# The opening of an attention block with routed gate: x tile by tile, a second load queue, two splits moved

**Trace summary.** How to read it: one execution, slowest core, us unless ns; L and a number is a source line. 1 busy time by engine, 2 the same in 40 slices (tenths; PEclk the granted TensorE clock), 3 DMA queues, 4 the chain that set the end, 5 groups by cost and what they waited for, 6 DMA issues and landing times.

```text
span 189.7 us, 2170 instructions; the slowest of 8 cores (188.1 to 189.7 us)
## 1 busy us (share of the span) xinstructions
PE 179.9 (95%) x828; PEld 148.3 (78%) x828; DVE 122.4 (65%) x218; ACT 68.9 (36%) x116; POOL 52.2 (28%) x43
## 2 busy tenths in 40 slices
PE   6599799969999999999999999999999999999993
PEld 5477588758888888888887888888888888888892
DVE  1578998579312176427778788999543999951341
ACT  3425854333234312213351767743320495000000
POOL 1454924930000000083330265420000099400000
PEclk9879999999999999999999999999999999999999
DMA  4999710000000000049992000392000101021111
GB/s 81 324 305 309 262 53 3 0 0 0 3 0 2 0 0 0 3 118 184 239 246 97 3 0 0 60 301 81 5 0 0 55 0 55 5 111 55 55 55 55
DMA packets 7434, 14.84 MB, mean 78 GB/s; under 512 B 1408, under 2 KB 1920, under 8 KB 7296
## 3 DMA queue, kind: packets, MB, share of 16 engines
q1 hardware_dynamic: 6272, 10.52, 17.6%
q0 software_dynamic: 1152, 4.19, 8.9%
HBM read 12.61 MB, written 2.10 MB: 78 GB/s over the span
## 4 chain that ended last, share of the span: by engine, by line
PE 85%; DVE 7%; DMA 4%; POOL 1%; SPq 1%; ACT 1%; issue 0%
PE ps L717 56%; PE ps L827 23%; DMA xn<-x 4%; DVE xn L476 3%; PE ps L787 2%; DVE h_lo L455 2%; DVE st L465 1%; PE ps L729 1%; POOL rstd L302 1%; PE ps L742 1%; PE ps L802 1%; PE ps L809 0%; PE ps L795 0%; ACT h L376 0%; ACT h_hi L355 0%
## 5 line engine op out<-in xcount | busy, mean ns | idle before, releaser
L827 PE MATMUL ps<-V_hi,PT_hi 128*128 128x512 f32 (+1 forms) x72 | 26.6, 370 | 0.0
L827 PE MATMUL ps<-V_hi,PT_lo 128*128 128x512 f32 (+1 forms) x72 | 26.4, 366 | 0.0
L827 PE MATMUL ps<-V_lo,PT_hi 128*128 128x512 f32 (+1 forms) x72 | 26.3, 366 | 0.0
L717 PE MATMUL ps<-yT_hi,xnT_hi 128*128 128x512 f32 x64 | 25.0, 390 | 0.0
L717 PE MATMUL ps<-yT_hi,xnT_lo 128*128 128x512 f32 x64 | 24.9, 389 | 0.0
L717 PE MATMUL ps<-yT_lo,xnT_hi 128*128 128x512 f32 x64 | 24.9, 389 | 0.0
L327 POOL DMA_INDIRECT rows<-expert_table,expert x8 | 8.6, 1081 | 50.0 <-DVE expert L550 41.1
L340 POOL TENSOR_TENSOR total<-total,st_keys 128x512 f32<-128x512 f32 x12 | 18.7, 1556 | 8.8 <-ACT st_keys L403 7.6
L388 ACT ACTIVATE st_keys<-ps 128x512 f32<-128x512 f32 x16 | 9.6, 598 | 26.4 <-PE ps L717 26.4
L455 DVE TENSOR_TENSOR PT_lo<-st_keys,PT_hi 128x512 fp32r<-128x512 f32 x16 | 18.7, 1184 | 0.0
L455 DVE TENSOR_TENSOR h_lo<-h,h_hi 128x512 fp32r<-128x512 f32 x8 | 8.8, 1103 | 12.6 <-ACT h_hi L355 12.6
(11 more groups left out here) (105 smaller groups left out, 358.0 us busy)
## 6 DMA issues: line engine op xcount, KB each, us to landing
xres<-x SPq DMA_DIRECT2D x1, 2048.0 KB, 10.6
out<-xres SPq DMA_DIRECT2D x7, 256.0 KB, 2.0
wk_raw<-Wk SPq DMA_DIRECT2D x4, 256.0 KB, 6.3
xn<-x SPq DMA_DIRECT2D x2, 512.0 KB, 8.0
w1g_raw<-W1g SPq DMA_DIRECT2D x4, 256.0 KB, 10.1
xn<-x SPq DMA_DIRECT2D x1, 1024.0 KB, 12.0
wv_raw<-WvT SPq DMA_DIRECT2D x1, 1024.0 KB, 11.2
wq_raw<-Wq SPq DMA_DIRECT2D x3, 256.0 KB, 7.1
```

The source lines that it names most:

```text
L717: mm = pe.matmul(dst, stat(a, k), mov(m, k), start=(k == 0 and s == 0), stop=(k == KC - 1 and s == 2))
L827: mm = pe.matmul(dst, PT[n][a][:, c, first:first + P], V[m][:, c, cols], start=(c == 0 and s == 0), stop=(c == NT - 1 and s == 2))
```

**Starting point.**

| | before |
|---|---|
| median of 3 runs | 192.27 us (191.57 to 193.01) |
| profiled execution | 191.46 us |
| span of its slowest core | 189.7 us |
| spans of the 8 cores | 188.1 to 189.7 us |
| PE (TensorE matmul) busy | 179.9 us, 95% |
| DVE (VectorE) busy | 122.4 us, 65% |
| ACT (ScalarE) busy | 68.9 us, 36% |
| POOL (GpSimd) busy | 52.2 us, 28% |
| 16 DMA engines, mean rate | 78 GB/s over the span, about 300 GB/s in the first 20 us |

**Task.**

```python
xn = layernorm(x)                                  # (1024, 512) per core, no scale or bias
q, k, v = xn @ Wq.T, xn @ Wk.T, xn @ Wv.T          # 512 x 512 weights
s = softmax(q @ k.T / sqrt(512)) @ v
scores = (relu(xn @ W1 + b1) @ W2 + b2) * sigmoid(tanh(xn @ Wg1 + bg1) @ Wg2 + bg2)
top = argmax(softmax(scores))                      # one of 16 experts for each token
g = silu(xn * expert_scales[top] + expert_biases[top])
out = x + s * g
```

**Modification.** SyncE no longer loads the first slice of Wk; ScalarE issues that load as its first instruction. The four x tiles of the first half are loaded singly, two between the third and the fourth weight step and two behind the fourth, each with a semaphore of its own, on which the moments wait tile by tile. VectorE splits the third slice of Wq ahead of the first moments. GpSimd does its Wk splits sooner, waits with the W1g splits until the four tiles are normalised, and with the Wv split until all four hidden chunks of the first half are split. ScalarE turns to x tiles 2 and 3 ahead of the third slice of W1g, not of the fourth. TensorE does the third step's product with Wk's lo part behind the turns of tiles 0 and 1, not behind tiles 2 and 3.

```diff
@@ -150,7 +150,7 @@
         wq_loaded = [sem(f"wq_loaded{k}") for k in range(KC)]
         wq0_loaded = sem("wq0_loaded")
         wk_loaded = [sem(f"wk_loaded{k}") for k in range(KC)]
-        x_loaded = [sem(f"x_loaded{i}") for i in range(3)]
+        x_loaded = [sem(f"x_loaded{i}") for i in range(TH + 1)]
         w1g_loaded = [sem(f"w1g_loaded{c}") for c in range(HC)]
         wv_loaded = sem("wv_loaded")
         bias_loaded = sem("bias_loaded")
@@ -234,7 +234,6 @@
                 if k == 0:
 
                     sp.dma_start(wq_raw[:, k, LEFT], Wq[feat, LEFT]).then_inc(wq0_loaded, 16)
-                    sp.dma_start(wk_raw[:, k, :], Wk[feat, :]).then_inc(wk_loaded[k], 16)
                     sp.dma_start(wq_raw[:, k, RIGHT], Wq[feat, RIGHT]).then_inc(wq_loaded[k], 16)
                     return
                 sp.dma_start(wq_raw[:, k, :], Wq[feat, :]).then_inc(wq_loaded[k], 16)
@@ -246,14 +245,16 @@
 
             load_qk(0)
             load_qk(1)
-            load_x(0, slice(0, 2))
             load_qk(2)
-            load_x(1, slice(2, 4))
+            load_x(0, slice(0, 1))
+            load_x(1, slice(1, 2))
             load_qk(3)
+            load_x(2, slice(2, 3))
+            load_x(3, slice(3, 4))
             for c in range(HC):
                 sp.dma_start(w1g_raw[:, c], W1g_in[c]).then_inc(w1g_loaded[c], 16)
             sp.dma_start(bcol[:], hidden_bias).then_inc(bias_loaded, 16)
-            load_x(2, slice(TH, NT))
+            load_x(TH, slice(TH, NT))
 
             sp.wait_ge(w2_zeroed, 1)
             sp.dma_start(w2raw[:, 0:HC // 2, 0:E], W2.rearrange("(c p) e -> p c e", p=P)).then_inc(w2_loaded, 16)
@@ -303,10 +304,11 @@
 
             wk_lo_part(0)
             wk_lo_part(1)
+            wk_lo_part(2)
             invert_std(0)
-            wk_lo_part(2)
+            wk_lo_part(3)
             invert_std(1)
-            wk_lo_part(3)
+            pool.wait_ge(normed, TH)
             for c in range(HC):
                 pool.wait_ge(w1_hi, c + 1)
                 pool.tensor_tensor(w1g[1][:, c], w1g_raw[:, c], w1g[0][:, c].bitcast(F32),
@@ -314,6 +316,7 @@
             invert_std(2)
             invert_std(3)
 
+            pool.wait_ge(h_lo, HC)
             pool.wait_ge(normed, NT)
             pool.wait_ge(wv_loaded, 16)
             pool.tensor_copy(wvT[0][:], wv_raw[:]).then_inc(wv_hi, 1)
@@ -404,6 +407,7 @@
                 act.wait_ge(p_ready, r)
                 split_hi(PT[n][0][:, c, :], st_keys[:, c, :], pt_hi)
 
+            act.dma_start(wk_raw[:, 0, :], Wk[0:P, :]).then_inc(wk_loaded[0], 16)
             act.wait_ge(wq0_loaded, 16)
             split_hi(wq[0][:, 0, LEFT], wq_raw[:, 0, LEFT], q0_hi)
             act.wait_ge(wk_loaded[0], 16)
@@ -416,7 +420,7 @@
             xt_hi_part(0)
             xt_hi_part(1)
             for c in range(HC):
-                if c == HC - 1:
+                if c == 2:
                     xt_hi_part(2)
                     xt_hi_part(3)
                 act.wait_ge(w1g_loaded[c], 16)
@@ -462,6 +466,7 @@
 
                 a, b = PAIRS[j]
                 for t in range(a, b):
+                    dve.wait_ge(x_loaded[min(t, TH)], 16)
                     dve.bn_stats(st[:, t, :], xn[:, t, :]).then_inc(stats_done, 1)
                 for t in range(a, b):
                     dve.wait_ge(stats_done, t + 1)
@@ -627,11 +632,9 @@
             dve.tensor_copy(wk[0][:, 0, RIGHT], wk_raw[:, 0, RIGHT]).then_inc(k0_hi_right, 1)
             wq_lo_part(0)
             wq_lo_part(1)
-            dve.wait_ge(x_loaded[0], 16)
+            wq_lo_part(2)
             moments(0)
-            wq_lo_part(2)
             apply_norm(0)
-            dve.wait_ge(x_loaded[1], 16)
             moments(1)
             wq_lo_part(3)
             apply_norm(1)
@@ -646,7 +649,6 @@
             dve.wait_ge(w2_split, 2)
             split_lo(w2s[:, :, LO:2 * LO], w2raw[:], w2s[:, :, 0:LO], w2_split)
 
-            dve.wait_ge(x_loaded[2], 16)
             moments(2)
 
             for u in range(U):
@@ -757,6 +759,8 @@
                 if k == KC - 1:
                     turn_x(0)
                     turn_x(1)
+                    pe.wait_ge(k_lo, k)
+                    a_products(k - 1, 0, 1)
                 pe.wait_ge(q_lo, k + 1)
                 a_products(k, 1, 0)
                 if k < KC - 2:
@@ -764,9 +768,8 @@
                     a_products(k, 0, 1)
             turn_x(2)
             turn_x(3)
-            for k in range(KC - 2, KC):
-                pe.wait_ge(k_lo, k + 1)
-                a_products(k, 0, 1, last=(k == KC - 1))
+            pe.wait_ge(k_lo, KC)
+            a_products(KC - 1, 0, 1, last=True)
 
             def unit_read(u):
                 if u in h_rank:
```

**After the run.** New time over old: 0.9853, so faster.

| | before | after |
|---|---|---|
| time, median | 192.06 us (4 runs, 191.57 to 193.01) | 189.22 us (4 runs, 188.94 to 189.99) |
| ratio, 95% interval | | 0.9853 (0.9811 to 0.9894) |
| profiled execution | 191.46 us | 189.23 us |
| span of its slowest core | 189.7 us | 187.4 us |
| first router product starts, 8 cores | 21.76 to 23.32 us, median 22.44 | 21.27 to 22.65 us, median 21.68 |

The time is 1.8 us more than the span of the slowest core in both kernels, so it follows that one core. The last two rows split the gain between the two profiled executions: about 0.8 us in the opening, about 1.5 us behind it.

What follows compares the result with a forecast made beforehand. The prediction took TensorE to bound the kernel, with only its idle time up to the first router product and one later gap winnable. Terms 1.2 + 0.4 + 1.5 = 3.1 us off 192.27 gave 189.2 us, range 187.7 to 190.8.

Steps and rivals of the forecast that it cites:

- the opening: Stretch up to the first router product; TensorE's idle time there was to shrink by 1.2 us plus 0.4 us.
- The later gap: TensorE's 1.49 us wait for VectorE's split of the fourth hidden chunk; holding the Wv split should remove it, 1.5 us.
- no new wait: After the fourth hidden chunk: VectorE next reads PSUM and Wv is wanted much later, so moving its split costs nothing.
- The norm of x tiles 2 and 3: VectorE before the first router product: freed of GpSimd's splits, it should end some 2 us sooner; 1.2 us counted.
- the limit of the opening: Between 17 us and the first router product, TensorE's remaining A products and transposes were to cap the gain at 1.2 us.
- The 0.4 us ahead of 17 us: Wk's first slice issued first on ScalarE's queue and third weight step ahead of x: TensorE starts sooner, 0.4 us.
- the sum of 3.1 us: Whole kernel: 1.2 and 0.4 us before the first router product plus 1.5 us at the fourth hidden chunk.

**Why the time was predicted right, and the opening wrong.**

**The main cause.** GpSimd's big splits, of W1g (the router's first weights) in the opening and of Wv behind it, ran beside VectorE instructions that stand on the path to TensorE's next product, and two waits on GpSimd move them away. With only these two waits added to the old kernel the time was 189.16 us, 0.9853 of before (0.9819 to 0.9887). The whole change has 189.22 us and the same 0.9853 (0.9811 to 0.9894). All the rest of it, the single x tiles, their later place, the second queue and the new orders, adds nothing that these runs can tell from zero (the two intervals still leave room for some tenths of a per cent). Of the two waits the one ahead of the Wv split is the larger for a single core: its median span went from 189.1 to 187.2 us with it alone, to 186.9 us with both, and is 186.75 us with the whole change.

**The later gap: right, and slightly under-sized.** I said that with the Wv split held behind the fourth hidden chunk the 1.5 us wait of TensorE goes whole and no new one comes. With that wait alone the time fell to 190.61 us (0.9907), and from the first router product to the end a core took 164.5 us instead of 166.4. That is 1.9 us, more than the idle time shown. Counted by starts, the waiting product came 1.90 us after its forerunner in the median core and the next one 0.34 us later, where 0.23 us is the pace of each; that makes 1.78 us of it, and the idle time in the profile is less because it is counted from the modelled end of the matmul before. In the changed kernel the same stretch takes 164.9 us; with both waits and the old opening it took 164.6 us.

**A new pause of about 0.3 us, from ScalarE's new order.** I expected no new wait. Behind the Wv wait itself there is none, but the new opening brings one at the first W2 product, and it is that 0.3 us. In the three kernels with ScalarE's old order this product starts 5.57 to 5.62 us behind the first router product in all 24 traced cores. In the four with the new order, those with one wait taken out or x loaded ahead again among them, it starts 5.75 to 5.98 us behind in all 32, also where the first router product itself starts as late as 25.06 us; so it is not the earlier start that costs this. The trace shows the way: between the last turned tile and A, ScalarE now makes two hi parts of W1g (1.15 us) and not one (0.62 us). In the slowest core VectorE stands 0.54 us waiting for A's hi part, then works without a break on A's lo parts, W2 and the next moments, and comes later to the lo part of the hidden chunk that TensorE waits for. No run puts ScalarE's order back alone, so the cause is read from the traces and not tested.

**How the two engines collide.** The split of the fourth chunk began at 36.85 us, GpSimd's Wv split ended at 39.56 us, and the chunk's split ended at 40.11 us, 0.55 us later. Alone it takes 0.69 us. So it did not run slowly, it stood until GpSimd's instruction was over or nearly so, and the profile counts that standing as VectorE's busy time. The Trainium skill, page "SBUF — State Buffer", section "Who interferes with whom", says that VectorE with two SBUF inputs, or in a two-port mode, and a GpSimd instruction that reads SBUF exclude each other for a whole instruction; the trace agrees, and the splits that read PSUM (xnT_lo, four in 2.48 us) keep their pace beside GpSimd's W1g split, both before and after.

**The norm of x tiles 2 and 3: shortened as said, but it does not end 2 us sooner.** The prediction was that this norm ends some 2 us sooner and that 1.2 us of it count. It took 1.96 us in six cores and 2.9 to 3.0 us in two before, 1.0 us in all after. I read 2.98 us from the slowest core and counted its saving as if nothing else moved. But the norm now starts later: x is loaded behind the third weight step, and the first moments start at 11.0 us in the median, before at 10.2. So the norm of tiles 2 and 3 starts at 18.2 us in the median, not 17.8. Its end moved by 0.7 us in the median (19.9 to 19.2 us), and by 0.7 us between the two slowest cores (20.87 to 20.20 us). The step that failed is the one that put the reordered loads down as free for x.

**TensorE was not the limit of the opening.** I said it would become the limit once the norm was shorter. In the changed kernel every core has TensorE waiting 0.65 to 0.81 us for the lo part of the turned tiles ahead of the first router product, so VectorE's chain is still the last to end. When the hold of the W1g split was taken out of the new kernel, the norm took 2.9 us in seven of eight cores, the first router product started at 23.9 instead of 21.7 us, and the time was 191.58 us. TensorE's own work hid none of that.

**The 0.4 us ahead of 17 us did not come.** It was to come from Wk's first slice being issued on ScalarE's queue and from the third weight step ahead of x. The first product of A starts at 5.1 us in the median before and at 5.0 us after. The Trainium skill, page "DMA: Bandwidth & Descriptors", section "Issuing engines are not separate DMA queues", says that a second issuing engine saves only issue time, as all queues use the same 16 engines; the trace agrees in so far as one issue takes about 0.4 us here, and the first product moved by 0.1 us, far less than the cores differ among themselves (4.4 to 6.1 us).

**Why the number still came out.** The opening was to give 1.6 us; the first router product came 0.8 us sooner, and 0.3 us of that was lost again at the first W2 product. The later gap was to give 1.5 us and gave 1.9, as the kernel with that wait alone shows. Both together are 2.4 us for the median core, whose span fell from 189.1 to 186.75 us, while the slowest core's fell from 190.1 to 187.4 us and the time from 192.06 to 189.22 us. So the sum of 3.1 us had one term too large, one too small and one that did not come, and it left out what the slowest core gains beyond the others. That the time lands on the forecast is in good part luck.

The time is that of the slowest of eight. In the two traces with the old loads and without the W1g wait, two and three cores had the 2.9 us norm, cores 1 and 3 in both. The traces show what parts them, and it is a close race: in these five cores GpSimd began the W1g split before VectorE began the norm of the second of the two tiles, or at most 0.04 us after, and that tile took 1.5 to 1.6 us; in the eleven others it began 0.13 us or more after, and the tile took 0.53 to 0.54 us. Adding the W1g wait to the Wv wait moved the median core from 187.2 to 186.9 us, but the slowest from 188.8 to 187.3 us. About 0.8 us of the latter remain when only cores at a granted clock of 0.993 or more are compared; the rest goes with cores of a lower clock, and with six and four runs it stays open whether the wait has a part in it.

With the new opening but without the wait ahead of the Wv split the time was 191.71 us, 0.9994 of before (0.9972 to 1.0016), no gain in time. The ratio with the Wv wait alone, 0.9907, times 0.9994 is 0.9901, and the whole change has 0.9853. The intervals of the three are wide enough for that difference, so it is not shown that the two parts give more together than apart. It also stays open what the second queue and the orders of TensorE and ScalarE do in time each alone.

**What to carry to other kernels.**

Before moving loads or orders, look for VectorE instructions that take a multiple of their usual time, and for the GpSimd instruction that ends just before them: a wait that puts the GpSimd work behind the critical instruction gave here as much as a rewritten opening (189.16 and 189.22 us, both with the wait ahead of the Wv split). On several cores read all of them, not only the slowest: a collision that only some cores have can set the time, and a fix that barely moves the median core can move the result. When data is loaded in a new order, follow both consumers down to the instruction that joins them; what one gains, the other may pay. An order moved for one stage can also come back in the next: ScalarE's second hi part ahead of A shows again as a pause of about 0.3 us, some 6 us later.

**What was unexpected in the hardware.**

A wait of 1.49 us in the profile cost 1.9 us of a core's time.

Two cores suggest that a low granted clock in the opening hurts or not by where it falls; no run tests it. In the run with both waits and the old opening, one core had TensorE at 0.50 of its full clock (the lower of its two levels, 1.2 and not 2.4 GHz) from 9 to 11 us, after it had been busy 0.26 of the microsecond from 7 to 8; its mean from 5 to 15 us was 0.83, and its span was 186.7 us, among the lowest. In the run with the Wv wait alone, one core was at 0.50 from 17 to 20 us, after it had not worked at all from 15 to 16 us. With a norm of tiles 2 and 3 of only 1.95 us, it had its first router product at 24.14 us and a span of 188.7 us, the longest of that run.
